# A graph layer's second linear product made twice, added from PSUM, with the experts' rows stored during the norm

## Chip, cores and metric

One core of one Trainium2 chip runs the whole program. The metric is the time of one execution on the device, in microseconds (us), as the median of several executions. Engines: PE (TensorE; PEld are its weight loads), DVE (VectorE), ACT (ScalarE), POOL (GpSimd), SP (SyncE, which here only issues DMAs). Every engine works through its own instructions in order; they wait for each other on semaphores.

## What is computed

6250 nodes with 256 numbers each, and 100000 weighted edges. A two-layer graph convolution with batch norm, a residual and a relu is added to x; then a feed-forward layer of 8 experts, each node's two best by a softmax gate, is added too.

```python
def gcn_conv(x, src, dst, w, W, b, n):
    xw = x @ W
    ...
    out = jax.ops.segment_sum(xw[src] * norm[:, None], dst, num_segments=n)
    return out + b
...
    out = jax.nn.relu(gcn_conv(x, src, dst, w, W1, b1, n))
    out = gcn_conv(out, src, dst, w, W2, b2, n)
    mean = out.mean(axis=0)
    var = out.var(axis=0)
    out = (out - mean) * jax.lax.rsqrt(var + BN_EPS) * gamma + beta
    return jax.nn.relu(out + identity)
...
    logits = xf @ gate_w + gate_b
    probs = jax.nn.softmax(logits, axis=-1)
    top2_vals, top2_idx = jax.lax.top_k(probs, 2)
    ...
        h = jax.nn.gelu(xf @ w1 + bb1, approximate=False)
        y = h @ w2 + bb2
        return (acc + we[:, None] * y, None)
...
x = x + gnn(_layernorm(x))
x = x + ffn(_layernorm(x))
```

## The kernel before

The nodes lie as 49 tiles of 128 (NT), in 7 chunks of 7 tiles (NCH, CH). `X` holds 256 numbers per node and tile; `ACC`, seen as `acc[:, k, node]` with two halves k, holds the neighbours' sums with the features on the partitions.

**Aggregation.** For each layer POOL gathers edge rows from a table in device memory (L571), DVE builds selection matrices, PE multiplies (L1476, L1512) and DVE adds into `acc`. As soon as a tile's sum is whole, PE makes its linear product (`linear`, L1435: the tile of `acc` is the stationary operand, W1 or W2 moves, two matmuls per tile, each two records in the trace). In layer 2 DVE's `finish` (L1035) multiplies the PSUM tile by `dinv`, adds the bias less a shift, and writes the rows over the same tile of `acc`; sums (L1043) and squares (ACT L719, DVE L1053) gather for the batch norm.

**Norm stage.** PE adds up both sums over the partitions (L1556), DVE and ACT make mean and scale (ACT's root is L742), and `bet` becomes the remaining shift. Then follow the 7 chunks. ACT writes the layer-normed input of a chunk into one half of `ring` (`norm_x`, L729), one chunk ahead; POOL adds `bet` to each tile (L592) and multiplies four tiles of `acc` by the scale (L587, `SCALED`); DVE multiplies the others (L1177), adds `acc` to the ring (L1182), takes relu and residual into `X` (L1185), and makes mean and variance of each row (L1188, L1192). With L1195 it hands the variance to ACT, which takes the root (L747); DVE ends the chunk with the inverse and the shifted mean (L1199). ACT normalises the chunk's rows into `acc` (L752), PE turns them (`turn_normed`, L1577) into PSUM, ACT copies the turned tiles back to `acc` (`copy_turned`, L736), and PE multiplies them with the gate's weights (`gate`, L1583). ACT copies chunk c only after its root of chunk c+1. SP stores a chunk's `X` to the output as soon as its statistics are done (L484).

**Choice and slots.** DVE makes softmax and the two best experts (from L1212 on), which sets `choice` (L1241), the ranks and the experts' ends (L1264). ACT normalises all rows once more into a two-chunk buffer `XN` (`expert_rows`, L766), POOL copies four numbers of the choice per node to the end of each row (L604), and SP stores each chunk of 260-number rows to `rows_for_experts` (L494). POOL then makes the expert of every tile of slots (L609 to L613). In 14 steps of three rotating buffers (HOTS) DVE builds one-hot matrices (L1291, L1293), ACT multiplies the places in (`places`, L772), DVE in every third step (L1297) and POOL in the others (L620) multiplies the tile numbers in, and PE adds up (L1608) the node of every slot, which DVE reads from L1303 on.

**Experts.** 105 tiles of slots: POOL gathers rows (L634), PE makes both products (L1634, L1642), ACT and DVE the functions, and POOL adds the results to the output (L646).

The order of the work is the order of the program on each engine; in the norm stage PE's is, for each chunk, seven `turn_normed` and then seven `gate`.

## Time and profile before

| | us |
|---|---|
| median of 3 executions (2787.96 to 2801.54) | 2788.39 |
| the profiled execution, its own time | 2796.21 |
| its span, first to last instruction | 2794.4 |
| norm stage, 2202.6 to 2288.4 of the span | 85.8 |
| last chunk's turning and gate, 2288.4 to 2301.0 | 12.6 |
| softmax and choice, 2301.0 to 2312.1 | 11.1 |
| ranks, row stores and slots, 2312.1 to 2373.8 | 61.7 |
| experts, 2373.8 to 2794.4 | 420.6 |

| engine | busy us | share of the span |
|---|---|---|
| PE | 2082.9 | 75% |
| DVE | 898.8 | 32% |
| ACT | 395.7 | 14% |
| POOL | 1696.5 | 61% |

The shares are means over stages with different limits, so they tell little about one stage. For that the time line of an engine is of use: each line gives a start, a duration, the instruction, and in brackets how long the engine stood idle before and what ended that. Instructions of one kind in a row are merged (xN), and their duration is then that of the group. The granted clock is that of PE, 1.00 for 2.4 GHz and 0.50 for 1.2 GHz.

### The profile page before, as it was taken

The page shows a single profiled execution, that of the slowest core. Times are in us where ns is not written, and L with a number is a line of the kernel's source. Part 1 is how long each engine was busy: PE and PEld are TensorE (multiplying, and loading weights), DVE is VectorE, ACT ScalarE, POOL GpSimd, SP SyncE. Part 2 cuts the span into 40 slices and gives each one's busy share as a digit, 9 for nine tenths or more (in the row PEclk, how much of TensorE's full clock was granted, in tenths as well). Part 3 has the DMA queues.
Part 4 walks back from the last instruction along what each step waited for, and adds up shares of the span by engine and source line. Part 5 has one row for each costly group of instructions (what it writes and reads, how often), then busy time and mean ns, then how long its engine had stood idle before and what let it go on. Part 6 is the DMA issues. An engine that isn't in the chain of part 4 may idle for free.

```text
span 2794.4 us, 33767 instructions
## 1 busy us (share of the span) xinstructions
PE 2082.9 (75%) x10594; PEld 1516.5 (54%) x10595; DVE 898.8 (32%) x2676; ACT 395.7 (14%) x1060; POOL 1696.5 (61%) x1679
## 2 busy tenths in 40 slices
PE   0354249788888877776787888888887473899998
PEld 0251024455555556665455555555555372799997
DVE  7970001121212113332122222222223587233332
ACT  1610000000000000110000000000000366344443
POOL 2887732466666666665666566665556554566665
PEclk9985569998998997777898899998989655899999
DMA  9992113454544543334454444444446313688886
GB/s 320 336 312 89 27 53 116 133 166 149 165 150 144 166 132 104 117 115 125 132 168 151 136 153 156 145 149 136 143 142 210 103 66 124 164 211 209 211 212 137
DMA packets 263542, 431.40 MB, mean 154 GB/s; under 512 B 38800, under 2 KB 147023, under 8 KB 263279
## 3 DMA queue, kind: packets, MB, share of 16 engines
q1 hardware_dynamic: 180591, 253.79, 27.7%
q0 software_dynamic: 81088, 173.80, 23.7%
q10 hardware_dynamic: 1728, 2.13, 0.2%
q8 instruction: 70, 1.15, 0.2%
q14 instruction: 65, 0.53, 0.1%
HBM read 339.36 MB, written 91.16 MB: 154 GB/s over the span
## 4 chain that ended last, share of the span: by engine, by line
PE 51%; another core or an unknown queue 17%; issue 16%; DVE 12%; DMA 2%; POOL 1%; ACT 1%; DVEq 1%; SPq 0%; POOLq 0%; ACTq 0%
PE psum L1476 18%; PE psum L1512 15%; PE psum L1634 6%; PE psum L1642 6%; PE psum L1435 4%; DVE arena L1091 3%; DMA out_dram<-ACC 1%; PE psum L1625 1%; DVE edge_cols L1182 1%; PE psum L1466 1%; DVE stats L1188 1%; DVE ACC L895 1%; DVE X L1185 1%; PE psum L1424 0%
## 5 line engine op out<-in xcount | busy, mean ns | idle before, releaser
L571 POOL DMA_INDIRECT arena<-conv_rows,edge_cols x1120 | 1063.1, 949 | 732.4 <-issue 338.5
L1476 PE MATMUL psum<-arena,X 128*128 128x512 f32 x1568 | 840.5, 659 | 185.9 <-issue 147.4
L1512 PEld LDWEIGHTS psum<-arena 128*128 128x128 f32 x4480 | 636.2, 208 | 409.6 <-issue 397.6
L1512 PE MATMUL psum<-arena 128*128 128x128 f32 x4480 | 673.9, 294 | 218.0 <-issue 204.9
L1476 PEld LDWEIGHTS psum<-arena,X 128*128 128x128 f32 x1568 | 302.8, 211 | 467.4 <-issue 456.6
L1115 DVE TENSOR_TENSOR ACC<-ACC,psum 128x256 f32 x80 | 33.6, 421 | 912.0 <-PE psum L1512 478.9
L556 POOL DMA_INDIRECT pair_weights<-scale_b,mean_b x224 | 252.1, 1125 | 117.4 <-issue 68.0
L1091 DVE TENSOR_SCALAR arena<-iota,edge_cols 128x128 f32<-128x128 f32 x1120 | 294.3, 368 | 6.1 <-issue 6.0
L646 POOL DMA_INDIRECT out_dram<-ACC x105 | 166.3, 1583 | 109.3 <-DMA out_dram<-ACC 79.9
L1634 PE MATMUL psum<-ACC,arena 128*128 128x128 f32 x1680 | 208.1, 277 | 0.2 <-DVE ACC L1324 0.2
L1634 PEld LDWEIGHTS psum<-ACC,arena 128*128 128x128 f32 x1680 | 199.3, 194 | 0.6 <-issue 0.6
L1642 PE MATMUL psum<-arena,ACC 128*128 x840 | 198.7, 380 | 0.3 <-ACT ACC L789 0.3
L709 ACT ACTIVATE X<-tmp,dinv 128x256 f32<-128x256 f32 x49 | 24.8, 508 | 1084.4 <-issue 911.0
L1642 PEld LDWEIGHTS psum<-arena,ACC 128*128 128x128 f32 x840 | 151.5, 190 | 16.9 <-issue 0.6
L719 ACT ACTIVATE ln<-ACC 128x256 f32<-128x256 f32 x49 | 20.4, 417 | 866.4 <-issue 644.2
L789 ACT ACTIVATE ACC<-psum,b1e 128x128 f32<-128x128 f32 x420 | 120.1, 369 | 110.7 <-issue 66.8
L1342 DVE TENSOR_TENSOR ACC<-psum,b2e 128x256 f32<-128x256 f32 x105 | 44.6, 425 | 251.6 <-PE psum L1642 171.8
L634 POOL DMA_INDIRECT ACC<-rows_for_experts,ACC x105 | 103.4, 984 | 35.7 <-issue 28.0
L1083 DVE COPY ACC<-psum 128x512 f32<-128x512 f32 (+1 forms) x25 | 15.9, 674 | 228.4 <-remote 126.6
L1395 PE MATMUL psum<-ACC,arena 128*128 128x6 bf16 x784 | 56.2, 202 | 34.9 <-DVE arena L962 30.2
L1435 PE MATMUL psum<-W1g,ACC 128*128 128x256 f32 x196 | 63.4, 444 | 15.6 <-DVE ACC L1106 9.7
L1395 PEld LDWEIGHTS psum<-ACC,arena 128*128 128x128 bf16 x784 | 51.5, 158 | 39.6 <-DVE arena L962 39.6
(284 smaller groups left out, 1377.9 us busy)
## 6 DMA issues: line engine op xcount, KB each, us to landing
arena<-pair_weights SPq DMA_DIRECT2D x329, 256.0 KB
arena<-in_L_ffn_W_dram SPq DMA_DIRECT2D x113, 512.0 KB, 8.4
pair_weights<-zeros SPq DMA_DIRECT2D x4, 12544.0 KB, 41.9
arena<-conv_rows,edge_cols POOLq DMA_INDIRECT x1120
arena<-pair_weights SPq DMA_DIRECT2D x9, 1792.0 KB
conv_rows<-X SPq DMA_DIRECT2D x14, 896.0 KB
X<-in_x_dram SPq DMA_DIRECT2D x12, 896.0 KB
rows_for_experts<-ACC SPq DMA_DIRECT2D x7, 910.0 KB, 4.4
```

Of the source, the lines that this page charges most:

```text
L556: pool.indirect_dma_start(pairs, bass.IndirectOffsetOnAxis(cell_i[:, t:t + 1], 0), cell_w[:, t:t + 1], None).then_inc(paired[b], 16)
L571: pool.indirect_dma_start(G[:, n * D:(n + 1) * D], None, y_tab[layer], bass.IndirectOffsetOnAxis(srcT[:, t:t + 1], 0)).then_inc(gathered[n ...
L634: pool.indirect_dma_start(xs[:, u * DX:(u + 1) * DX], None, rows_x, bass.IndirectOffsetOnAxis(slot_i[:, n:n + 1], 0)).then_inc(xs_in[u // ...
L646: pool.indirect_dma_start(out, bass.IndirectOffsetOnAxis(slot_i[:, n:n + 1], 0), ys[:, u * D:(u + 1) * D], None, bounds_check=N - 1, oob_i ...
L789: ins = a.activation(hT[:, slot * H + c * P:slot * H + (c + 1) * P], psum[:, 2 + slot, c * P:(c + 1) * P], ACT.Gelu, bias=b1e[:, bass.ds(e ...
L1091: v.tensor_scalar(S[:, n * P:(n + 1) * P], iota[:, 0:P], dst_rel[:, t:t + 1], wT[:, t:t + 1], ALU.is_equal, ALU.mult).then_inc(s_ready, 1)
L1395: ins = m.matmul(bank(2 + h, 6 * DQ)[:, r * 6:(r + 1) * 6], hot[:, :, j], w_group[:, (q * GT + j) * 6:(q * GT + j + 1) * 6], start=(j == 0 ...
L1435: ins = m.matmul(bank(4 + n % 2, D), acc[:, k, t * P:(t + 1) * P], W[:, k * D:(k + 1) * D], start=(k == 0), stop=(k == KC - 1))
L1476: ins = m.matmul(bank(6 + c, BW), X[:, t * D + c * P:t * D + (c + 1) * P], table, start=(t == 0), stop=(t == NT - 1))
L1512: ins = m.matmul(bank(2 * (k % 2) + c, P), G[:, n * D + c * P:n * D + (c + 1) * P], S[:, n * P:(n + 1) * P], start=(j == 0), stop=(j == GT ...
L1634: ins = m.matmul(psum[:, 2 + s, c * P:(c + 1) * P], w1s[:, s4 * KC * H + k * H + c * P:s4 * KC * H + k * H + (c + 1) * P], xsT[:, s * D + ...
L1642: ins = m.matmul(bank(4 + s, D), hT[:, s * H + c * P:s * H + (c + 1) * P], w2e[:, bass.ds(e * (HC * D) + c * D, D)], start=(c == 0), stop= ...
```

## The change

Layer 2's products are no longer kept. `finish` writes each product into one of two row buffers (`z_row`), from which sums and squares are taken, and `acc` keeps the neighbours' sums. In the norm stage DVE multiplies W2 by the scale once, and PE makes the product of every tile again (`conv`) into six places in three banks of PSUM (0, 1, 6). DVE multiplies each by `dinv` and adds it to the normalised input in one instruction per tile, and the scaling of `acc` on DVE and POOL and the addition of `acc` go. The shift takes in the bias (`mean_b` is now bias less mean). The normalised inputs have buffers in `arena` too and run three chunks ahead (AHEAD). The turned tiles share banks two by two, and ACT copies two at a time.

The normalised rows that ACT writes into `acc` are stored to `rows_for_experts` from there, two stores of 128-number pieces per chunk, behind the chunk's output store on SP's queue; `copy_turned`, which overwrites them, waits for that. The choice's four columns go out in one store of 16-byte pieces. `expert_rows`, `XN` and POOL's copies go. POOL's tile numbers in every third step (c % 3 == 2) move to ACT, as seven instructions.

PE, from the end of the batch norm's sums to the gate of chunk 1, before (`ident` turns, `gw` is the gate):

```order
L1556 MATMUL psum<-ln,not_pad 128x256
L1577 MATMUL psum<-ident,ACC 128x128 x14
L1583 MATMUL psum<-gw,ACC 128x8 x14
L1577 MATMUL psum<-ident,ACC 128x128 x14
L1583 MATMUL psum<-gw,ACC 128x8 x14
L1577 MATMUL psum<-ident,ACC 128x128 x14
```

and now (`W2g` is the product, 14 matmuls a chunk):

```order
L1546 MATMUL psum<-ln,not_pad 128x256
L1586 MATMUL psum<-W2g,ACC 128x256 x28
L1567 MATMUL psum<-ident,ACC 128x128 x14
L1575 MATMUL psum<-gw,ACC 128x8 x14
L1586 MATMUL psum<-W2g,ACC 128x256 x14
L1567 MATMUL psum<-ident,ACC 128x128 x14
L1575 MATMUL psum<-gw,ACC 128x8 x14
```

The products of chunks 0 and 1 stand ahead of the first turning, and that of chunk 2 between the gate of chunk 0 and the turning of chunk 1; so on to chunk 6.

ACT, from layer 2's squares to the first normalised rows, before (writes of `rstd`, `nmr` inputs to `edge_cols` are `norm_x`, `ln<-scale_b` is the batch norm's root):

```order
L719 ACTIVATE ln<-ACC 128x256 x49
L729 ACTIVATE edge_cols<-X,nmr,rstd 128x256 x7
L742 ACTIVATE ln<-scale_b 128x256
L729 ACTIVATE edge_cols<-X,nmr,rstd 128x256 x7
L747 ACTIVATE rstd<-rstd 128x7
L752 ACTIVATE ACC<-X,nmr,rstd 128x2x128 x7
```

and now:

```order
L723 ACTIVATE ln<-edge_cols 128x256 x49
L735 ACTIVATE edge_cols<-X,nmr,rstd 128x256 x7
L735 ACTIVATE arena<-X,nmr,rstd 128x256 x14
L751 ACTIVATE ln<-scale_b 128x256
L755 ACTIVATE rstd<-rstd 128x7
L760 ACTIVATE ACC<-X,nmr,rstd 128x2x128 x7
```

Three chunks of `norm_x` stand ahead of the root, where one stood.

ACT, from the softmax's exponential to the end of the slot steps, before (`place` marks L772):

```order
L758 ACT_TABLE_LOAD
L758 ACTIVATE ACC<-ACC 128x392
L766 ACTIVATE ACC<-X,nmr,rstd 128x256 x35
L772 ACTIVATE ACC<-ACC,place 128x7x105 x3
L766 ACTIVATE ACC<-X,nmr,rstd 128x256 x7
L772 ACTIVATE ACC<-ACC,place 128x7x105 x3
L766 ACTIVATE ACC<-X,nmr,rstd 128x256 x7
L772 ACTIVATE ACC<-ACC,place 128x7x105 x8
```

and now, its first rows (two more such pairs and two products follow):

```order
L766 ACT_TABLE_LOAD
L766 ACTIVATE ACC<-ACC 128x392
L772 ACTIVATE ACC<-ACC,place 128x7x105 x3
L775 ACTIVATE ACC<-ACC 128x105 x7
L772 ACTIVATE ACC<-ACC,place 128x7x105 x3
L775 ACTIVATE ACC<-ACC 128x105 x7
L772 ACTIVATE ACC<-ACC,place 128x7x105 x3
```

The 49 rows of `expert_rows` are gone from ahead of and between the products, and seven small instructions stand behind every third product.

```diff
+        AHEAD = 3
...
-        def slot(n):
-            return ring[:, n * D:(n + 1) * D]
+        def norms(c):
+
+            at = (1, 2, 3, 0, 1, 0, 1)[c] * CH * D
+            return (ring if c in (0, NCH - 2, NCH - 1) else arena)[:, at:at + CH * D]
+
+        def slot(q):
+            return norms(q // CH)[:, q % CH * D:(q % CH + 1) * D]
...
+        def conv_of(j):
+            return psum[:, (0, 1, 6)[j // 2 % 3], j % 2 * D:(j % 2 + 1) * D]
...
-                for c in range(NCH):
-                    sp.wait_ge(xn_ready, CH * (c + 1))
-                    sp.wait_ge(choice_in, c + 1)
-                    r0 = (c % 2) * CH * DX
-                    sp.dma_start(rows_of(rows_x, c), tile3(XN[:, r0:r0 + CH * DX])).then_inc(xn_stored[c % 2], 16)
+                    sp.wait_ge(n_ready, CH * (c + 1))
+                    for k in range(KC):
+                        sp.dma_start(rows_of(rows_x, c)[:, :, k * P:(k + 1) * P],
+                                     tile3(acc[:, k, c * CH * P:(c + 1) * CH * P])).then_inc(xn_stored[c % 2], 16)
+                sp.wait_ge(choice_set, 1)
+                sp.dma_start(rows_x[0:NP, D:DX].rearrange("(t p) d -> p t d", p=P), tile3(choice, NT)).then_inc(choice_in, 16)
...
-                pool.wait_ge(bn_set, 1)
-                for c in range(NCH):
-                    for t in range(c * CH, c * CH + SCALED if c else 0):
-                        rows = acc[:, :, t * P:(t + 1) * P]
-                        g.tensor_tensor(rows, rows, scale_b[:, :].rearrange("p (c n) -> p c n", c=KC),
-                                        ALU.mult).then_inc(lb_ready, 1)
-                    for j in range(CH):
-                        pool.wait_ge(ln_ready, c * CH + j + 1)
-                        a = slot(c % 2 * CH + j)
-                        g.tensor_tensor(a, a, bet[:, :], ALU.add).then_inc(lb_ready, 1)
+                pool.wait_ge(bn_set, 2)
+                for q in range(NT):
+                    pool.wait_ge(ln_ready, q + 1)
+                    g.tensor_tensor(slot(q), slot(q), bet[:, :], ALU.add).then_inc(lb_ready, 1)
...
-                pool.wait_ge(choice_set, 1)
-                for c in range(NCH):
-                    if c >= 2:
-                        pool.wait_ge(xn_stored[c % 2], 16 * (c // 2))
-                    g.tensor_copy(tile3(XN[:, (c % 2) * CH * DX:(c % 2 + 1) * CH * DX])[:, :, D:DX],
-                                  choice[:, 4 * CH * c:4 * CH * (c + 1)].rearrange("p (t k) -> p t k", k=4)
-                                  ).then_inc(choice_in, 1)
...
-                for c in range(2 * NCH):
-                    if c % HOTS == 0:
-                        continue
+                for c in range(1, 2 * NCH, HOTS):
...
-                                 acc[:, :, t * P:(t + 1) * P], ACT.Square).then_inc(sq_ready, 1)
+                                 z_row(i).rearrange("p (c n) -> p c n", c=KC), ACT.Square).then_inc(sq_ready, 1)
...
+                    act.wait_ge(xn_stored[c % 2], 32 * (c // 2 + 1))
+                    for j in range(0, CH, 2):
+                        q, n = c * CH + j, min(2, CH - j)
+                        act.wait_ge(n_turned, q + n)
+                        a.activation(acc[:, :, q * P:(q + n) * P].rearrange("p c (t n) -> p c t n", n=P),
+                                     turned_pair(j, n).rearrange("p (t c n) -> p c t n", c=KC, n=P),
+                                     ACT.Copy).then_inc(n_copied, n)
...
-                norm_x(0)
+                for c in range(AHEAD):
+                    norm_x(c)
                 act.wait_ge(var_set, 3)
                 a.activation(sd_b, scale_b[:, :], ACT.Sqrt).then_inc(sd_set, 1)
-                norm_x(1)
...
-                    if c + 2 < NCH:
-                        norm_x(c + 2)
+                    if c + AHEAD < NCH:
+                        norm_x(c + AHEAD)
...
-                def expert_rows(c):
-                    if c >= 2:
-                        act.wait_ge(xn_stored[c % 2], 16 * (c // 2))
-                    for j in range(CH):
-                        n, t = (c % 2) * CH + j, CH * c + j
-                        a.activation(XN[:, n * DX:n * DX + D], X[:, t * D:(t + 1) * D], ACT.Identity,
-                                     bias=nmr[:, t:t + 1], scale=rstd[:, t:t + 1]).then_inc(xn_ready, 1)
...
-                for c in range(NCH - 2):
-                    expert_rows(c)
+                    ins = a.activation(node[:, :, 0], at.rearrange("p n t -> p t n"), ACT.Copy, scale=place[:, 0:1])
+                    if c % HOTS == 2:
+                        for t in range(CH):
+                            ins = a.activation(node[:, t, 1], at[:, :, t], ACT.Copy, scale=float(c % NCH * CH + t + 1))
+                    ins.then_inc(hot_place, 1)
+
                 for c in range(2 * NCH):
                     places(c)
-                    if c in (2, 5):
-                        expert_rows(NCH - 2 + c // 3)
...
                         shifted = b2g[:, :] if i == 0 else b2_shifted[:, :]
-                        v.scalar_tensor_tensor(out=out_rows, in0=bank(4 + n % 2, D).rearrange("p (c n) -> p c n", c=KC),
-                                               scalar=dinv[:, t:t + 1],
-                                               in1=shifted.rearrange("p (c n) -> p c n", c=KC),
-                                               op0=ALU.mult, op1=ALU.add).then_inc(lin_used, 1)
+                        v.scalar_tensor_tensor(out=z_row(i), in0=bank(4 + n % 2, D), scalar=dinv[:, t:t + 1],
+                                               in1=shifted, op0=ALU.mult, op1=ALU.add).then_inc(lin_used, 1)
...
+                chain(v.tensor_tensor(mean_b[:, :], b2_shifted[:, :], mean_z[:, :], ALU.subtract))
                 dve.wait_ge(sd_set, 3)
                 chain(v.reciprocal(scale_b[:, :], sd_b))
                 chain(v.tensor_tensor(scale_b[:, :], scale_b[:, :], gam[:, :], ALU.mult))
+                W2 = W2g[:, :].rearrange("p (c d) -> p c d", c=KC)
+                v.tensor_tensor(W2, W2, scale_b[:, :].unsqueeze(1).broadcast_to([P, KC, D]), ALU.mult).then_inc(bn_set, 1)
                 chain(v.tensor_tensor(mean_b[:, :], mean_b[:, :], scale_b[:, :], ALU.mult))
-                v.tensor_tensor(bet[:, :], bet[:, :], mean_b[:, :], ALU.subtract).then_inc(bn_set, 1)
+                v.tensor_tensor(bet[:, :], bet[:, :], mean_b[:, :], ALU.add).then_inc(bn_set, 1)
...
                 for c in range(NCH):
-                    n0 = c % 2 * CH * D
-                    l3 = tile3(ring[:, n0:n0 + CH * D])
-                    conv = [acc[:, k, c * CH * P:(c + 1) * CH * P].rearrange("p (t n) -> p t n", n=P) for k in range(KC)]
-                    own = SCALED if c else 0
-                    for k in range(KC):
-                        ins = v.tensor_tensor(conv[k][:, own:], conv[k][:, own:], scale_b[:, k * P:(k + 1) * P].unsqueeze(1).broadcast_to(
-                            [P, CH - own, P]), ALU.mult)
-                    chain(ins)
-                    dve.wait_ge(lb_ready, CH * (c + 1) + SCALED * c)
-                    for k in range(KC):
-                        ins = v.tensor_tensor(l3[:, :, k * P:(k + 1) * P], l3[:, :, k * P:(k + 1) * P], conv[k], ALU.add)
-                    chain(ins)
+                    for j in range(CH):
+                        q = c * CH + j
+                        dve.wait_ge(lb_ready, q + 1)
+                        dve.wait_ge(conv_ready, min(q + 2 - j % 2, (c + 1) * CH))
+                        v.scalar_tensor_tensor(out=slot(q), in0=conv_of(j), scalar=dinv[:, q:q + 1], in1=slot(q),
+                                               op0=ALU.mult, op1=ALU.add).then_inc(conv_used, 1)
+                    dve.wait_ge(conv_used, CH * (c + 1))
                     xc = X[:, c * CH * D:(c + 1) * CH * D]
-                    chain(v.scalar_tensor_tensor(out=xc, in0=ring[:, n0:n0 + CH * D], scalar=0.0, in1=xc,
+                    chain(v.scalar_tensor_tensor(out=xc, in0=norms(c), scalar=0.0, in1=xc,
...
-                for j in range(CH):
-                    q = (NCH - 1) * CH + j
-                    dve.wait_ge(n_turned, q + 1)
-                    v.tensor_copy(acc[:, :, q * P:(q + 1) * P], turned(j).rearrange("p (c n) -> p c n", c=KC)
-                                  ).then_inc(n_copied, 1)
+                for j in range(0, CH, 2):
+                    n = min(2, CH - j)
+                    dve.wait_ge(n_turned, (NCH - 1) * CH + j + n)
+                    v.tensor_copy(last_turned[:, j * D:(j + n) * D], turned_pair(j, n)).then_inc(n_copied, n)
                 dve.wait_ge(logit_done, 1)
+                for n in range(2):
+                    dve.wait_ge(xn_stored[n], 32 * SLOT_CH[n])
...
                     pe.wait_ge(n_copied, q + 1)
+                    at = (q - (NCH - 1) * CH) * D
                     for k in range(KC):
-                        m.matmul(bank(2, T8)[:, q * NX:(q + 1) * NX], acc[:, k, q * P:(q + 1) * P],
+                        rows = acc[:, k, q * P:(q + 1) * P] if at < 0 else last_turned[:, at + k * P:at + (k + 1) * P]
+                        m.matmul(bank(2, T8)[:, q * NX:(q + 1) * NX], rows,
                                  gw[:, k * NX:(k + 1) * NX], start=(k == 0), stop=(k == KC - 1))

+                def conv(c):
+                    for j in range(CH):
+                        q = c * CH + j
+                        if j == CH - 1:
+                            pe.wait_ge(conv_used, c * CH + 2)
+                        elif c and j % 2 == 0:
+                            pe.wait_ge(conv_used, c * CH if j == 0 else (c - 1) * CH + j + 2)
+                        for k in range(KC):
+                            ins = m.matmul(conv_of(j), acc[:, k, q * P:(q + 1) * P], W2g[:, k * D:(k + 1) * D],
+                                           start=(k == 0), stop=(k == KC - 1))
+                        ins.then_inc(conv_ready, 1)
+
+                pe.wait_ge(bn_set, 1)
+                conv(0)
                 for c in range(NCH):
+                    if c + 1 < NCH:
+                        conv(c + 1)
...
                 for c in range(2 * NCH):
                     pe.wait_ge(hot_ready, c + 1 + c // HOTS + 1)
                     pe.wait_ge(hot_place, c + 1)
-                    if c % HOTS:
-                        pe.wait_ge(hot_tile, c - c // HOTS)
+                    if c % HOTS == 1:
+                        pe.wait_ge(hot_tile, c // HOTS + 1)
```

## Rows read from the trace of the kernel before

**Rows 1.** Stages: start:end, us, busy PE, PEld, DVE, ACT, POOL, clock, DMA.

```profile
2202.60:2288.40 85.80, 48.26 (x227) 44.76 (x227) 78.13 (x175) 49.62 (x123) 71.14 (x73) 0.53 0.20 68
...
2312.10:2373.80 61.70, 21.97 (x104) 14.94 (x104) 43.29 (x82) 37.25 (x49) 29.53 (x30) 0.53 0.42 140
```

**Rows 2.** Time line of DVE, norm: start us, us, engine line op operands.

```profile
2221.47 3.04 DVE L1182 TENSOR_TENSOR edge_cols<-edge_cols,ACC 128x896 f32<-128x896 f32 x2
...
2230.13 0.18 DVE L1195 TENSOR_SCALAR rstd<-mv 128x7 f32<-128x7 f32 x1
...
2231.03 0.65 DVE L1199 SCALAR_TENSOR_TENSOR nmr<-mv,rstd 128x7 f32<-128x7 f32 x1
...
2280.07 2.09 DVE L1182 TENSOR_TENSOR edge_cols<-edge_cols,ACC 128x896 f32<-128x896 f32 x2
...
2282.20 2.03 DVE L1185 SCALAR_TENSOR_TENSOR X<-edge_cols,X 128x1792 f32<-128x1792 f32 x1
...
2287.37 0.17 DVE L1195 TENSOR_SCALAR rstd<-mv 128x7 f32<-128x7 f32 x1
```

**Rows 3.** Time line of ACT over the same stretch.

```profile
2189.86 3.53 ACT L729 ACTIVATE edge_cols<-X,nmr,rstd 128x256 f32<-128x256 f32 x7
...
2198.94 0.42 ACT L742 ACTIVATE ln<-scale_b 128x256 f32<-128x256 f32 x1 [5.55 <-DVE dscr L1163]
...
2230.34 0.21 ACT L747 ACTIVATE rstd<-rstd 128x7 f32<-128x7 f32 x1 [3.96 <-DVE rstd L1195]
...
2230.46 2.01 ACT L736 ACTIVATE ACC<-psum 128x256 f32<-128x256 f32 x7
...
2232.31 3.57 ACT L752 ACTIVATE ACC<-X,nmr,rstd 128x256 f32<-128x256 f32 x7
```

**Rows 4.** Time line of PE there: gate of chunk 0, gate of chunk 5.

```profile
2230.88 6.14 PE L1583 MATMUL psum<-gw,ACC 128*128 128x8 f32 x28 [7.20 <-ACT ACC L736]
...
2288.11 3.91 PE L1583 MATMUL psum<-gw,ACC 128*128 128x8 f32 x28 [0.70 <-ACT ACC L736]
```

**Rows 5.** Chain of work: one tile's linear product at either clock level.

```profile
2142.95 0.87 PE psum L1435 x4
...
2179.41 1.71 PE psum L1435 x4
```

**Rows 6.** Time line of DVE: a PSUM tile scaled, and a row added.

```profile
2187.84 0.47 DVE L1035 SCALAR_TENSOR_TENSOR ACC<-psum,dinv,mean_b 128x256 f32<-128x256 f32 x1
```

**Rows 7.** One-us slices, columns as rows 1: work resumes, clock rises, twice.

```profile
2380.00:2381.00 1.00, 0.70 (x4) 0.71 (x4) 0.00 (x1) 0.00 (x0) 0.86 (x1) 0.50 0.48 133
...
2386.00:2387.00 1.00, 1.00 (x10) 1.00 (x10) 0.73 (x4) 0.99 (x2) 0.00 (x0) 0.92 0.12 37
...
2420.00:2421.00 1.00, 0.37 (x2) 0.37 (x3) 0.00 (x0) 0.00 (x0) 0.69 (x2) 0.65 0.99 156
...
2423.00:2424.00 1.00, 1.00 (x8) 1.00 (x7) 0.00 (x0) 0.00 (x0) 0.70 (x2) 0.65 0.69 109
```

**Rows 8.** Time line of DVE after the choice.

```profile
2323.59 0.15 DVE L1264 COPY dscr<-zeros 128x1 f32<-128x1 f32 x1
...
2330.48 0.60 DVE L1291 TENSOR_TENSOR ACC<-tmp,ACC 128x735 bf16<-128x735 bf16 x1 [0.23 <-DVE ACC L1283]
...
2373.85 0.33 DVE L1303 TENSOR_SCALAR ACC<-psum,spare 128x105 f32<-128x105 f32 x1 [3.42 <-PE psum L1611]
```

**Rows 9.** Time line of POOL (GpSimd) there.

```profile
2332.75 0.21 POOL L604 COPY ACC<-ACC 128x28 f32<-128x28 f32 x1 [4.13 <-DMA rows_for_experts<-ACC]
...
2342.99 0.27 POOL L613 CAST ACC<-ACC 128x105 int32<-128x105 f32 x1
```

**Rows 10.** Groups of ACT there, by shape: count, busy us, mean ns, idle.

```profile
L772 ACT ACTIVATE ACC<-ACC,place 128x735 bf16<-128x735 bf16 x14 | 20.0, 1458 | 16.4 <-DVE ACC L1291 16.4
```

**Rows 11.** DMA queues, 260 to 330 us: packets, MB, share of 16 engines.

```profile
q0 software_dynamic: 1792, 0.03, 1.9%
```

**Rows 12.** Line 494, the row stores: issue to landing.

```profile
DMA to landing us min/median/max: 4.2/4.4/6.7
```

56 lines of the change are left out of this document (26 added, 30 removed).

## Prediction, made before the changed kernel was run

> **What bounds the kernel now.** I read the busy table by stages first, then the engines' time lines inside the stage that changes, then the rows that price the new work. The change leaves the aggregation and the experts' loop as they are; it touches the norm stage (2202.6 to 2288.4 us, 85.8 us) and the choice of slots (2312.1 to 2373.8 us, 61.7 us). In the first DVE is busy 78.1 of 85.8 us, PE 48.3 at a granted clock of 0.53, so mostly on the lower of its two levels, 1.2 GHz; in the second no engine is near full [rows 1]. DVE sets the pace of the norm. I call V(c) the end of L1195, which hands chunk c's variance to ACT: V(1) is at 2230.31, V(6) at 2287.54, so five periods take 57.2 us, 11.4 each [rows 2]. PE waits in every period: after V(1) ACT takes a root and copies the turned tiles of chunk 0 (L736), and only then come the 28 gate matmul records of chunk 0 (L1583), 6.14 us from 2230.88 on [rows 3, 4]. So PE's queue is in order, and its gate step for chunk c cannot begin before V(c+1). Today nobody hurries for it, since DVE takes nothing from PE there. After the choice, GpSimd's copies of the choice wait for one row store after another (L604, the last at 2332.75), and its list of experts per tile ends at 2343.26 (L613); the slot loop begins on DVE at 2330.48 and its sum is read at 2373.85 [rows 8, 9].
>
> **The change part by part.** *DVE's chunk work.* Out go the scaling (L1177) and the addition (L1182, 3.04 us for two halves beside GpSimd, 2.09 alone) [rows 2]; in come seven additions of a PSUM tile, like L1035 at 0.47 [rows 6]: 7 x 0.47 = 3.3, with the gaps 3.4. From V(c) to the mean's last step is 1.4 (2230.31 to 2231.68), from the start of L1185 to V 5.4 (2282.20 to 2287.54) [rows 2]. By itself a DVE period would be 1.4 + 3.4 + 0.1 + 5.4 = 10.3 against 11.4. Whether seven such additions are slowed by GpSimd no row shows; the bounds are 0.47 each and, with L1182's ratio 3.04/2.09, 0.68, so 3.4 to 4.9; I take 3.4, since GpSimd loses its scaling and runs chunks ahead. The Trainium skill, "SBUF — State Buffer", section "Who interferes with whom", says that a DVE instruction with at most one SBUF input does not contend with GpSimd, one with two does. By that rule the step is 3.4, by the ratio of L1182's rows 4.9; the forecast doesn't feel it, since PE delivers later than either, but the third rival below would come out 5 x 1.5 = 7.5 us later.
>
> *PE's chunk work, and where it stands.* The product is made again: per tile four records, 0.87 us at the full clock, 1.71 at the lower level [rows 5], per chunk 6.1 or 12.0. The order of instructions puts the product of chunk c+2 behind the gate of chunk c. That gate waits for V(c+1), and DVE needs the product of chunk c+2 right after V(c+1). What was slack on PE becomes a chain. For the five periods from V(1) to V(6):
> root and first copy after V: 0.57 today (2230.31 to 2230.88) [rows 2, 4]; the copies now hold two tiles, for which I add half of 2.01/7 = 0.29 [rows 3] and round: 0.75;
> gate: 6.0 at the lower level (6.14 less what overlaps), 3.9 where the clock rose meanwhile (2288.11 on) [rows 4]; I take 6.0, because PE has been idle ahead of it;
> product: PE starts it on the lower level. At the head of the experts' loop work began in the slice 2380 to 2381 and the clock rose in 2386 to 2387; after a pause it began in 2420 to 2421 and the clock was back in 2423 to 2424 [rows 7], so 3 to 6 us of work; taking 4.4, 2.6 tiles pass at 1.71, the other 4.4 at 0.87: 8.25;
> last tile to DVE and its addition: 0.2 + 0.5; then 0.1 and 5.4.
> The period is 0.75 + 6.0 + 8.25 + 0.7 + 0.1 + 5.4 = 21.2. In it PE works some 17 us and pauses about 4, so each period starts on the lower level again. Five periods take 106 instead of 57.2: **+48.8 us**.
>
> *Before V(1).* ACT now normalises three chunks ahead of the root for the batch norm: 2189.86 + 3 x 3.5 = 2200.4 instead of 2198.94 [rows 3], +1.4 on the path. Multiplying W2 by the scale is one DVE instruction of 512 columns; bounds are 0.47 (256 columns, L1035) and 1.05 (896 columns, half of L1182 alone) [rows 2, 6], I take 0.7. The extra subtraction stands in the wait for the root (0.42 of L742) [rows 3] and costs nothing while that wait lasts, 0.4 without it. PE thus starts chunk 0's product near 2203.7 and is done 8.2 later; V(0) is near 2218.2; chunk 1's product was made meanwhile, so V(1) follows after 10.3, near 2228.5: **-1.8**.
>
> *Row stores in the norm.* ACT has chunk c's normalised rows some 5.7 us after V(c) (root 0.2, copies about 1.9, L752 3.6) [rows 3]. Two stores follow on SP's queue (one of that size lands after 4.2 to 6.7 today [rows 12]), and ACT's copy after V(c+1) waits for them. A 21 us period covers that; in an 11 us period it might add 1 to 2 us once, for chunk 0. SP holds these behind the output store of the same chunk, and nothing urgent is queued behind them.
>
> *Tail.* Today chunk 5's gate took 3.9 with a risen clock [rows 4]; after a pause it takes 6.0: **+2** (0 to 2.1).
>
> *After the choice.* GpSimd's list no longer waits for stores; it can start when DVE has set the ends, at 2323.6 [rows 8], and its 10.3 us (2332.96 to 2343.26) [rows 9] end near 2334, about when the second slot piece needs it. ACT becomes the longest: 14 products of 1.43 (20.0/14) [rows 10] plus 28 small ones of 105 columns, which nothing shows; bounds 0.21 (7 columns, L747) and 0.42 (256 columns, L742) [rows 3], together 25.9 to 31.8. With 0.65 ahead, 0.9 of waits and 2.2 for the last matmuls and the read-out, the loop takes 29.6 to 35.5 against 43.4 now (2330.48 to 2373.85) [rows 8]: -7.9 to -13.8, I take **-11**.
>
> *The choice columns* go out as 6272 runs of 16 bytes, with the first weight loads behind them on SP's queue. Bounds: 1792 packets that GpSimd scatters, 16 bytes each (0.03 MB), took 1.9% of 16 engines' 70 us, 11.9 ns each [rows 11], so 6272 on 16 engines 4.7 us; or today's row store, 896 runs of 1040 bytes in a median of 4.4 us [rows 12], seven times that, 31 us. The first gather comes some 52 us after the choice, so either end costs nothing; should small runs need twice the upper bound, 62 us, it would be 9 to 10. I take 0, nearer to the packet row because it is the one with runs of this size. The Trainium skill, "DMA: Bandwidth & Descriptors", section "Specifications", asks for 512 bytes or more for full rate, and says that less is read, modified and written. By that rule the store is slow for its bytes and the sum would move towards those 9; by the packet row it doesn't move.
>
> *Sum:* -1.8 + 48.8 + 2 - 11 = **+38.0**. Against the profiled execution (2796.21 for a span of 2794.4) that is 2834.2; that execution lies 7.8 over the median of 2788.39, so I state 2788.4 + 38.0 = **2826.4**.
>
> **The rivals.**
> *PE stays on the higher level.* The product keeps it busy enough through each pause. Gate 3.9, product 6.1: period 16.95, five 84.8, +27.6; tail 0: 27.6 - 1.8 - 11 = +14.8, **2803**. For it: the clock did rise at times in this stage (2288.11). Against: 0.53 on average [rows 1].
> *PE never leaves the lower level there.* Product 12.0: period 24.95, five 124.8, +67.6 - 1.8 + 2 - 11 = +56.8, **2845**. For it: that same 0.53. Against: dense work raised the clock within 6 us [rows 7].
> *The product is hidden, and the kernel gets faster.* If PE has chunk c+2's product ready at V(c+1), DVE's 10.3 is the period: 5 x 10.3 - 57.2 = -5.7, and -5.7 - 1.8 - 11 = -18.5, **2770**. It turns on the period alone: below 13.6 the change gains, at 11.2 it gains 0.5%. For it: PE pauses 7.20 us ahead of the gate today [rows 4], time enough for 6.1 us. Against: the gate stands in the queue ahead of the product.
> *The rows aren't there in time* (choice columns late, or weights behind them): +38 + 9, **2835**.
>
> **How the numbers follow.** Chances: forecast 0.62, higher level 0.13, lower level 0.12, hidden 0.06, late rows 0.07. The forecast's own bounds (clock rise after 3 to 6 us, so 7.6 to 9.1 for the product, five times; slot loop 7.9 to 13.8; W2 step, tail) give 2817 to 2834. The range reaches to the higher level's 2803 with a few us of room, and to the lower level's 2845: 2800 to 2846. About 0.5% (13.9 us) is what a measurement of this kernel can tell from no change. Faster by more: 0.06, the hidden product. Within: half of the higher-level case and some mixture with it, 0.14. Slower: 0.80.
>
> **What would show each step.** The additions' idle time on DVE should be ended by PE's product, some 12 us a period, and V to V should be near 21; the gate's first matmul should stand about 0.75 after V and the product right behind it, its first tiles at 1.7 us and its last at 0.9. The root of the batch norm should start near 2200.4. GpSimd's list should end before the third slot piece, and ACT should be busy through the slot loop. I am wrong if DVE's additions find their tiles ready, or if the period is under 14.

## The result, and the profile after

The changed kernel takes 2836.49 us (median of 10 runs, 2824.95 to 2842.20) against 2797.73 of the kernel before (median of 10, 2783.37 to 2808.99): a ratio of 1.0144, 95% interval 1.0119 to 1.0170, so 33 to 48 us more. The forecast was 38.0 us more, and 2826.4 for a base of 2788.4; on the base measured here the same difference gives 2835.7. The profiled execution has a span of 2830.7 us, 36.3 over that of the kernel before.

By terms (V(c) as ahead, the end of the step that hands chunk c's variance to ACT, L1186 now; "sums" is DVE's first read of the batch sums):

| stretch | before | after | moved | forecast |
|---|---|---|---|---|
| sums (2197.05, now 2198.63) to V(1) | 33.26 | 31.44 | -1.8 | -1.8 |
| V(1) to V(6), five periods | 57.23 | 104.42 | +47.2 | +48.8 |
| V(6) to the softmax's first step | 13.41 | 16.70 | +3.3 | +2 |
| softmax, choice, ranks up to the ends | 22.7 | 22.7 | 0 | 0 |
| ends (2323.66, now 2373.89) to the slots' sum | 50.19 | 38.89 | -11.3 | -11 |
| slots' sum to the last instruction | 420.55 | 417.92 | -2.6 | 0 |
| start to sums | 2197.05 | 2198.63 | +1.6 | 0 |

The last two are the stages that the change leaves as they were; the experts' loop took 418 to 421 us in the profiles of this study, whichever kernel, so its -2.6 says nothing.

The busy table by stages, norm and choice of slots (columns as in [rows 1]):

```profile
2202.60:2334.50 131.90, 95.05 (x420) 83.95 (x420) 65.53 (x198) 44.43 (x96) 36.00 (x49) 0.76 0.27 84
2362.30:2412.80 50.50, 21.60 (x104) 14.64 (x104) 39.75 (x83) 26.94 (x42) 19.05 (x19) 0.54 0.26 44
```

Answering to [rows 1]: the norm grew from 85.8 to 131.9 us while DVE's busy time in it fell from 78.1 to 65.5. DVE no longer sets the pace. The groups of DVE's additions in the norm, by shape (count, busy us, mean ns, idle before and what ended it), say who does:

```profile
L1172 DVE SCALAR_TENSOR_TENSOR arena<-psum,dinv,arena 128x256 f32<-128x256 f32 x28 | 12.1, 477 | 34.8 <-PE psum L1586 34.8
L1172 DVE SCALAR_TENSOR_TENSOR edge_cols<-psum,dinv,edge_cols 128x256 f32<-128x256 f32 x21 | 9.3, 480 | 28.4 <-PE psum L1586 28.4
```

34.8 + 28.4 = 63.2 us of idle time stand ahead of L1172, all of it ended by TensorE's product. The time line of DVE, answering to [rows 2, 8]:

```profile
2229.88 0.19 DVE L1186 TENSOR_SCALAR rstd<-mv 128x7 f32<-128x7 f32 x1
...
2251.98 0.17 DVE L1186 TENSOR_SCALAR rstd<-mv 128x7 f32<-128x7 f32 x1
...
2262.68 0.88 DVE L1172 SCALAR_TENSOR_TENSOR arena<-psum,dinv,arena 128x256 f32<-128x256 f32 x2 [9.63 <-PE psum L1586]
...
2266.12 1.35 DVE L1172 SCALAR_TENSOR_TENSOR arena<-psum,dinv,arena 128x256 f32<-128x256 f32 x3 [0.85 <-PE psum L1586]
...
2272.68 0.17 DVE L1186 TENSOR_SCALAR rstd<-mv 128x7 f32<-128x7 f32 x1
...
2334.32 0.17 DVE L1186 TENSOR_SCALAR rstd<-mv 128x7 f32<-128x7 f32 x1
...
2351.19 0.57 DVE L1203 TENSOR_TENSOR ACC<-psum,gb 128x392 f32<-128x392 f32 x1 [2.41 <-PE psum L1601]
...
2373.82 0.15 DVE L1256 COPY dscr<-zeros 128x1 f32<-128x1 f32 x1
```

and of PE (gate, product; the last row is the gate of chunk 5, answering to [rows 4]):

```profile
2252.93 6.14 PE L1575 MATMUL psum<-gw,ACC 128*128 128x8 f32 x28 [5.22 <-ACT ACC L743]
2258.93 7.95 PE L1586 MATMUL psum<-W2g,ACC 128*128 128x256 f32 x28
...
2335.27 6.14 PE L1575 MATMUL psum<-gw,ACC 128*128 128x8 f32 x28 [5.23 <-ACT ACC L743]
```

One period, from V(2) = 2252.15 to V(3) = 2272.85: 0.78 until the gate's first matmul, 6.00 until the product's, 7.95 until the product's end at 2266.88, 0.59 until the last addition's end (2267.47), 5.38 for the rest of DVE's work. The prediction had 0.75, 6.0, 8.25, 0.7 and 5.5. The clock in the next period, in slices of one microsecond (clock: third value from the end):

```profile
2273.00:2274.00 1.00, 0.37 (x2) 0.37 (x2) 0.54 (x3) 1.00 (x4) 0.00 (x0) 0.50 1.02 348
...
2281.00:2282.00 1.00, 1.00 (x4) 0.77 (x3) 0.00 (x0) 0.68 (x2) 1.00 (x2) 0.50 0.97 290
...
2283.00:2284.00 1.00, 1.00 (x6) 0.90 (x5) 0.73 (x2) 0.00 (x0) 0.64 (x1) 1.00 0.00 0
```

The gate and the product's first tiles run at 1.2 GHz, and the level rises within the product. ACT's time line, answering to [rows 3], has the late root for the batch norm and the one copy that waited for a row store:

```profile
2201.40 0.40 ACT L751 ACTIVATE ln<-scale_b 128x256 f32<-128x256 f32 x1
...
2231.38 1.85 ACT L743 ACTIVATE ACC<-psum 128x512 f32<-128x512 f32 x4 [1.06 <-DMA rows_for_experts<-ACC]
```

After the choice, GpSimd's list, ACT's groups in the slot loop, and the read of the slots' sum on DVE, answering to [rows 8 to 10]:

```profile
2374.08 0.57 POOL L614 TENSOR_SCALAR ACC<-tile_at,endx 128x105 f32<-128x105 f32 x1 [19.93 <-DVE dscr L1256]
...
2382.63 1.12 POOL L618 CAST ACC<-ACC 128x105 int32<-128x105 f32 x1
```

```profile
L772 ACT ACTIVATE ACC<-ACC,place 128x735 bf16<-128x735 bf16 x14 | 20.2, 1474 | 30.6 <-DVE ACC L1283 30.4
L775 ACT ACTIVATE ACC<-ACC 128x105 bf16<-128x105 bf16 x28 | 7.5, 351 | 0.0
```

```profile
2412.78 0.33 DVE L1295 TENSOR_SCALAR ACC<-psum,spare 128x105 f32<-128x105 f32 x1 [3.73 <-PE psum L1619]
```

GpSimd begins its list with the ends and is done at 2383.75, and ACT works 27.7 (20.2 + 7.5) of the 31.7 us from the first slot piece to the sum: 14 products of 1.47 and 28 small copies. The choice columns' store, issued at 2362.39, landed after

```profile
DMA to landing us min/median/max: 10.8/10.8/10.8
```

against a first gather at 2414.94, so it cost nothing.

### The profile page after: what moved, and what is told of

The parts are those of the page before. It is cut to its first block, busy times and chain, and to the rows that moved or that the text cites. A ratio compares the mean times of both kernels' runs of the same rounds, so it can differ in the third digit from the quotient of the medians.

```text
span 2830.7 us, 34169 instructions
## 1 busy us (share of the span) xinstructions
PE 2130.5 (75%) x10790; PEld 1555.5 (55%) x10791; DVE 881.0 (31%) x2696; ACT 377.4 (13%) x1021; POOL 1650.7 (58%) x1644
## 4 chain that ended last, share of the span: by engine, by line
PE 50%; another core or an unknown queue 17%; issue 12%; DVE 7%; SPq 7%; DMA 4%; ACT 1%; DVEq 0%; POOL 0%; POOLq 0%; ACTq 0%
PE psum L1466 18%; PE psum L1502 15%; PE psum L1642 5%; PE psum L1650 5%; PE psum L1427 3%; DVE arena L1084 3%; SPq L442 3%; DMA out_dram<-ACC 3%; SPq L433 2%; PE psum L1586 2%; PE psum L1575 1%; SPq L444 1%; PE psum L1633 1%; DMA arena<-pair_weights 1%
## 5 line engine op out<-in xcount | busy, mean ns | idle before, releaser
L723 ACT ACTIVATE ln<-edge_cols 128x256 f32<-128x256 f32 x49 | 20.5, 417 | 868.4 <-issue 583.0
```

## The experiments

Each ratio is against the kernel before, run on the same chip. The chips differ (the kernel before took 2830.83 us on that of the first four experiments, 2797.3 to 2797.5 on those of the others, the surplus ahead of the batch sums), so ratios and stretches are compared, not times.

**The product ahead of the gate.** My theory: a chain V(c+1), root, copies, gate(c), product(c+2), additions, V(c+2), made by the gate's place in PE's queue.

```diff
+                conv(1)
                 for c in range(NCH):
-                    if c + 1 < NCH:
-                        conv(c + 1)
                     lag = 2 if c == NCH - 1 else CH
                     for j in range(CH + lag):
+                        if j == CH and c + 2 < NCH:
+                            conv(c + 2)
                         if j < CH:
                             turn_normed(c, j)
```

> The changed kernel with one edit: TensorE issues the product of chunk c+2 ahead of the gate of chunk c instead of behind it. My theory (a chain through the gate: root, copy, gate, product, additions, 20.5 to 22 us from V to V): the product no longer waits for V(c+1), so the period falls to what one engine's own work needs. DVE by itself needs 10.3; TensorE needs gate, product and turn, 3.9 + 6.1 + 1.0 = 11.0 at the higher clock level, 6.1 + 7.9 + 1.7 = 15.7 with pauses. I expect 11 to 13, so five periods of 55 to 65 instead of 104.4: 39 to 49 us less than the changed kernel, between 10 below the kernel before and level with it. Rival 1 (TensorE's throughput on a low clock is the bound, the order doesn't matter): period 15.7 or more, at most 26 us less, at least 10 above the kernel before. Rival 2 (the additions wait for something else than the product): period stays at 20.5.

Ratio 0.9953 (0.9931 to 0.9975): faster than the kernel before. V(1) to V(6) takes 55.3 us, 11.05 a period, as the theory had it; the whole program is 13 us below the kernel before, a little past the expected 0 to 10. The five periods in the busy table, and a product and a gate on PE:

```profile
2264.00:2319.40 55.40, 53.50 (x335) 49.32 (x333) 46.40 (x141) 37.40 (x82) 18.24 (x24) 0.94 0.54 167
```

```profile
2284.15 6.21 PE L1586 MATMUL psum<-W2g,ACC 128*128 128x256 f32 x28
2290.20 3.19 PE L1575 MATMUL psum<-gw,ACC 128*128 128x8 f32 x28
```

The same instructions, none left out: PE is busy 53.5 of 55.4 us, the granted clock is 0.94, product and gate take 6.21 and 3.19. Of the 9.8 us that a period lost, 5.2 are PE's pause ahead of the gate, and 4.6 the clock (the gate took 6.14 and the product 7.90 before). The first rival is excluded (the period is under 15.7), and so is the second (it is not 20.5).

**Half a gate.** A dose on the chain; this kernel leaves out half of the gate's input columns, so its logits are other numbers:

```diff
-                    for k in range(KC):
+                    for k in range(1):
...
-                                 gw[:, k * NX:(k + 1) * NX], start=(k == 0), stop=(k == KC - 1))
+                                 gw[:, k * NX:(k + 1) * NX], start=True, stop=True)
```

> The changed kernel with half of the gate's matmuls left out (only the first 128 of 256 input columns are multiplied, so the logits and all that follows from them are other numbers; the work behind the gate is the same in size). If the gate stands whole on the chain, 14 records less of 0.22 us take 3.0 us from each period: 17.5 instead of 20.5, 15 us in five periods, and about 1 more in the tail, some 16 us in all. If the gate were beside the chain (the product alone is late), the period stays at 20.5 and only the tail gains its 1 us. If less work between pauses keeps the clock lower, the product takes up to 0.9 longer and the period is 18.4.

Ratio 1.0068 (1.0039 to 1.0098). V(1) to V(6) is 91.7, 18.3 a period: 2.55 less than in the changed kernel. PE's gate and product of one chunk:

```profile
2299.61 3.16 PE L1575 MATMUL psum<-gw,ACC 128*128 128x8 f32 x14 [5.23 <-ACT ACC L743]
2302.61 7.79 PE L1586 MATMUL psum<-W2g,ACC 128*128 128x256 f32 x28
```

The gate lost 2.98 (6.14 to 3.16). The five products averaged 8.54 (9.13, 8.27, 7.79, 9.24, 8.28) where they had averaged 7.90: 0.6 came back in the clock. So the whole gate stands on the chain, and the third case (18.4) is the one that came. The tail gained more than expected, 5.1 instead of 1 (16.70 to 11.59): 3.0 are the gate of chunk 5, which stands whole on that path, and the rest the halved gates of chunk 6 behind it.

**The other link.** PE's order as changed, but ACT copies a chunk's turned tiles before the next root:

```diff
                     a.activation(rstd[:, tiles], rstd[:, tiles], ACT.Sqrt).then_inc(sd_set, 1)
-                    if c:
-                        copy_turned(c - 1)
...
                         norm_x(c + AHEAD)
+                    if c < NCH - 1:
+                        copy_turned(c)
```

> The changed kernel with the other link of the chain cut: TensorE's order stays, but ACT copies the turned tiles of chunk c right after it has normalised that chunk, and not after the root of chunk c+1, so the gate of chunk c no longer waits for V(c+1). The gate then starts when chunk c's rows are stored and copied, about 12 us after V(c) (5.5 to the last normalised tile, 1 to issue, 4.7 to land, then the copies); product and additions of chunk c+2 follow, V(c+2) 28 to 32 us after V(c): period 14 to 16, so 24 to 34 us less than the changed kernel in five periods, and still 13 to 23 more than the kernel before. If the gate's wait for V(c+1) had not been the link, the period stays at 20.5.

Ratio 1.0034 (1.0009 to 1.0060). The periods are 22.4, 11.0, 20.2, 10.7 and 19.8, 84.1 in all, against 104.4: 20 less, somewhat under the expected 24 to 34. Two gates on PE:

```profile
2259.80 5.75 PE L1575 MATMUL psum<-gw,ACC 128*128 128x8 f32 x28 [4.55 <-ACT ACC L743]
...
2275.57 3.19 PE L1575 MATMUL psum<-gw,ACC 128*128 128x8 f32 x28
```

Every second gate finds its copies made (no idle time ahead of it, 3.19); the others still wait for ACT's copy 3.9 to 4.6 us. Ahead of the last of these, ACT's copy had itself stood 5.03 us behind a row store. The link through V(c+1) is confirmed; cutting it is worth 20 us of the five periods, where changing PE's order is worth 49.

**The second half of the change alone**, on the norm as before: rows stored in the norm, choice columns by themselves, list without wait, tile numbers on ACT.

```diff
-                    sp.wait_ge(xn_ready, CH * (c + 1))
-                    sp.wait_ge(choice_in, c + 1)
-                    sp.dma_start(rows_of(rows_x, c), tile3(XN[:, r0:r0 + CH * DX])).then_inc(xn_stored[c % 2], 16)
+                    sp.wait_ge(n_ready, CH * (c + 1))
+                    for k in range(KC):
+                        sp.dma_start(rows_of(rows_x, c)[:, :, k * P:(k + 1) * P],
+                                     tile3(acc[:, k, c * CH * P:(c + 1) * CH * P])).then_inc(xn_stored[c % 2], 16)
...
```

> The kernel before with the second half of the change alone: experts' rows stored from the normalised tiles during the norm, the choice columns stored by themselves, GpSimd's list without its wait for stores, and the tile numbers of every third slot piece on ACT; the norm's arithmetic stays as it was. By my terms the stage from the ends of the experts to the slots' sum falls from 50.2 to 38.9 us as in the changed kernel (11.3 less). The norm's period is 11.4 here, so the stores are less well covered: ACT's copy of a chunk's turned tiles waits for stores issued 6 to 8 us after V and landing 4.7 later, about 1 us after the next V; if that reaches DVE it costs 1 in each of six periods, if not nothing. So 5 to 11 us less than the kernel before, a ratio of 0.996 to 0.998. A rival: the row stores cost the norm as much as the slot stage gains (ratio 1.000 or above), and then the change had no gain to give anywhere.

Ratio 0.9984 (0.9960 to 1.0008): between 11 us less and 2 more, not to be told from no change, so the ratio alone does not exclude the rival of that expectation. The stretches do: V(1) to V(6) 57.20 (57.23 before), ends to slots' sum 38.74 (50.19 before, so 11.4 less, as in the changed kernel), V(6) to the softmax 17.04 (13.41 before, so 3.6 more). ACT's copy for chunk 5 and PE's gate of that chunk:

```profile
2325.33 2.04 ACT L728 ACTIVATE ACC<-psum 128x256 f32<-128x256 f32 x7 [1.29 <-DMA rows_for_experts<-ACC]
```

```profile
2325.76 6.14 PE L1569 MATMUL psum<-gw,ACC 128*128 128x8 f32 x28 [1.43 <-ACT ACC L728]
```

The store did not reach DVE in any of the five periods, but at the end nothing hides it: the copy waits 1.29 for it, and the gate behind it runs 6.14 instead of the 3.91 of [rows 4]. 11.4 - 3.6 = 7.8, a ratio of 0.9972, lies within the interval.

**Tile numbers back on GpSimd**, in the reordered kernel:

```diff
-                for c in range(1, 2 * NCH, HOTS):
+                for c in range(2 * NCH):
+                    if c % HOTS == 0:
+                        continue
...
-                    if c % HOTS == 2:
-                        for t in range(CH):
-                            ins = a.activation(node[:, t, 1], at[:, :, t], ACT.Copy, scale=float(c % NCH * CH + t + 1))
```

> The reordered kernel with the slot loop's tile numbers given back to GpSimd in two of three pieces, as before the change, so ACT has the 14 products alone. In the changed kernel the loop from the ends of the experts to the slots' sum takes 38.9 us, three pieces 6.07, and ACT is busy through it (4.38 for three products and 1.88 for seven small copies). If ACT is what sets that pace, three pieces fall to DVE's own 5.1 (3 x 1.27 + 1.28), about 4 us less in all: 35. If GpSimd slows DVE while both work (its instruction beside GpSimd took 1.19 instead of 0.59), a second GpSimd instruction adds another 0.6 and the pace is 6.3: 38.9 to 40. I hold the second for somewhat likelier.

Ratio 0.9969 (0.9948 to 0.9991). From the ends to the slots' sum 44.5 us, not 39 to 40 and not 35: both ideas were too kind. DVE and GpSimd in the slot loop:

```profile
2382.32 2.10 DVE L1282 TENSOR_TENSOR ACC<-tmp,ACC 128x735 bf16<-128x735 bf16 x1
...
2388.76 0.58 DVE L1282 TENSOR_TENSOR ACC<-tmp,ACC 128x735 bf16<-128x735 bf16 x1
...
2393.36 0.33 DVE L1294 TENSOR_SCALAR ACC<-psum,spare 128x105 f32<-128x105 f32 x1 [3.42 <-PE psum L1619]
```

```profile
2381.88 2.07 POOL L625 TENSOR_TENSOR ACC<-ACC 128x735 bf16<-128x735 bf16 x1 [2.85 <-DVE ACC L1282]
```

L1282 takes 0.58 with GpSimd quiet and 2.10 where GpSimd's product began first: it ends 0.47 after GpSimd's does (2383.95), so it was held until that one was done, not slowed by 0.6. Three pieces now take 7.55 us (6.07 in the changed kernel). The profiled execution is 24 us over this kernel's median, but it is late by then already (its batch sums start at 2219.30, those of the kernel with the other link cut, on the same chip, at 2195.85). Of the 11.3 us that the slot stage gained, 5.6 are the move of these products to ACT. The rest goes with the earlier list: in the kernel before, the slot matmuls had waited for GpSimd's first product, which stood behind that list (1.37 us in the changed kernel):

```profile
2345.04 1.41 PE L1608 MATMUL psum<-ACC 128*128 128x210 bf16 x7 [10.67 <-POOL ACC L620]
```

The Trainium skill, "SBUF — State Buffer", section "Who interferes with whom", says that a DVE instruction with two SBUF inputs contends with a GpSimd instruction that reads SBUF, that the ports the two engines share are an exclusive lock, and that the order of issue decides which of them is blocked. These rows agree: GpSimd's product began 0.44 ahead, and DVE's instruction took 2.10 for 0.58.

**The clock.** The prediction took each period to start at 1.2 GHz because PE pauses ahead of the gate. Idle matmuls in that pause test it:

```diff
+                        if j == CH and c < NCH - 1:
+                            for n in range(14):
+                                m.matmul(psum[:, 2, T8:T8 + 112], ident[:, :], ident[:, 0:112], start=True, stop=True)
                         if j >= lag:
```

> The changed kernel with 14 idle matmuls (28 records of 112 columns into unused columns of the logits' bank) ahead of each of the first six gates, in TensorE's pause of 5.2 us: it prices the clock. If the pause is what sends the granted clock back to the lower level, the gate takes 3.9 instead of 6.1 and the product 6.1 instead of 7.8 to 8.2: period near 17.0, five periods 85 instead of 104.4, about 19 us less than the changed kernel (near 2817 where that is at 2836). If the clock doesn't rise for such matmuls, gate and product stay as they are and the idle matmuls, which take some 6.2 us at the lower level, delay each gate by about 1: period 21.5, 5 us more. If the clock plays no part in the time of these instructions, no change in either.

Ratio 1.0118 (1.0073 to 1.0164), V(1) to V(6) 99.8: 4.6 less, not 19. One chunk on PE (idle matmuls, gate, product):

```profile
2306.63 3.28 PE L1601 MATMUL psum<-ident 128*128 128x112 f32 x28
2312.01 3.67 PE L1575 MATMUL psum<-gw,ACC 128*128 128x8 f32 x28 [2.11 <-ACT ACC L743]
2315.54 9.28 PE L1586 MATMUL psum<-W2g,ACC 128*128 128x256 f32 x28
```

The gate ran at the higher level for most of its 3.67 us, and the product, with no pause ahead, took 9.28. Two of the five gates took 5.9 and 6.1 all the same. With 22 idle matmuls the pause is filled but for 0.33 us:

> The changed kernel with 22 idle matmuls instead of 14 ahead of the gates, so that they fill the pause (44 records of 0.117 us at the higher level, 5.15 us, against 5.2). With 14 a pause of 2.1 us was left ahead of each gate, and the clock fell at the gate's start or during it, so the period was 20.0 and not 17.0. If that last pause did it, gate and product now run at the higher level: 3.2 to 3.9 and 6.1, period 16.3 to 17.0. If the clock falls with the gate itself, although nothing pauses, the period stays near 20.

V(1) to V(6) is 93.6 in the one execution there is, 18.7 a period: neither 17 nor 20. The gates took 3.3 to 4.3, the products 7.7 to 9.3; one of each:

```profile
2256.13 3.29 PE L1575 MATMUL psum<-gw,ACC 128*128 128x8 f32 x28 [0.33 <-ACT ACC L743]
2259.28 7.98 PE L1586 MATMUL psum<-W2g,ACC 128*128 128x256 f32 x28
```

Three slices at the end of that gate (columns as above; PE busy is the value behind the length, the clock the third from the end):

```profile
2258.00:2259.00 1.00, 1.00 (x11) 1.00 (x10) 0.00 (x0) 1.00 (x3) 0.00 (x0) 1.00 0.06 18
2259.00:2260.00 1.00, 1.00 (x7) 0.95 (x7) 0.00 (x0) 1.00 (x3) 0.00 (x0) 0.90 0.00 0
2260.00:2261.00 1.00, 1.00 (x3) 0.80 (x3) 0.00 (x0) 1.00 (x3) 0.00 (x0) 0.50 0.00 0
```

PE is busy without a gap, and the clock goes from 1.00 to 0.50 all the same, as the gate's records (28 of 8 columns) end and the product begins. The reordered kernel shows it without idle matmuls: PE is busy 1.00 in every slice from 2267 on, and behind a gate, while the next tiles are turned, the clock falls:

```profile
2293.00:2294.00 1.00, 1.00 (x11) 1.00 (x11) 0.97 (x4) 1.00 (x4) 1.00 (x2) 1.00 1.03 282
2294.00:2295.00 1.00, 1.00 (x8) 1.00 (x7) 1.00 (x4) 0.58 (x2) 1.00 (x3) 0.61 1.04 290
2295.00:2296.00 1.00, 1.00 (x5) 0.91 (x4) 0.97 (x10) 0.00 (x0) 1.00 (x2) 0.50 0.29 82
```

Then wide records (112 columns) were put between the gate's, in the kernel with 22 idle matmuls:

```diff
+                    for k in range(KC if at < 0 else 0):
+                        m.matmul(psum[:, 2, T8:T8 + 112], acc[:, k, q * P:(q + 1) * P], ident[:, 0:112], start=True, stop=True)
```

> What lowers TensorE's clock, now that filling the pause did not keep it up: with 22 idle matmuls ahead of the gates the gate ran at the higher level (3.3 to 4.3), but the clock fell at its end and the product took 7.7 to 9.3. This kernel adds, behind each tile's gate, two idle matmuls with the same weights and 112 columns, so that half the records of the gate's stretch are wide; the stretch grows from 3.3 to 6.4 us at the higher level (12 at the lower). If the gate's narrow records (8 columns, each behind a weight load) are what lowers the clock, it now stays up through gate and product: product 6.1 to 6.4. If the clock falls after the long pauseless stretch whatever the records are, the product again takes 7.7 to 9.3. The time as a whole says little here (the idle work costs 3 us a period).

Two of the five products behind them, in the one execution there is:

```profile
2274.07 6.22 PE L1588 MATMUL psum<-W2g,ACC 128*128 128x256 f32 x28
...
2315.78 8.10 PE L1588 MATMUL psum<-W2g,ACC 128*128 128x256 f32 x28
```

Four took 6.22 (the first row is one of them), each behind a stretch of 6.3 us in which gate and idle records alternate; in the fifth (last row) the clock fell within that stretch, at about 2309, and the product took 8.10. So the pause, which my prediction named, shows in the gate's level (6.14 behind it, 3.3 to 4.3 with it filled) and does not decide the product's: with nothing but the gate's records ahead of it the product began at the lower level, with wide ones between them it mostly did not. What exactly lowers the clock stays open: in the reordered kernel gates of 3.19 stand between products, and the clock fell behind two of five of them. The four periods with such a product are 19.3 to 19.8 (the fifth is 24.3), with 3.0 of idle work in each, so by my estimate the higher level would give about 16.4: the 16.95 of the rival was nearly right, but no kernel here got there by filling the pause.

**Towards a better kernel.** The reordered kernel with ACT two chunks ahead instead of three, and the last chunk's tiles in seven banks:

```diff
-        AHEAD = 3
+        AHEAD = 2
...
+            if c == NCH - 1:
+                return bank((0, 1, 3, 4, 5, 6, 7)[j], D)
```

> The reordered kernel (product of chunk c+2 ahead of the gate of chunk c) with two small terms taken back: ACT normalises two chunks ahead of the root for the batch norm instead of three (DVE waited 1.09 us for that root, so about 0.9 less before V(1)), and the last chunk's turned tiles go to seven PSUM banks and are copied one by one as in the kernel before (the stretch from the end of chunk 5's gate to the softmax was 9.93 with pairs, 9.08 before: 0.85 less). Some 1.7 us less than the reordered kernel in its stages, so a ratio of 0.993 to 0.996 to the kernel before. If the shorter lead makes a later chunk wait for its normalised input, the periods grow above 11.05 and the gain is lost.

Ratio 0.9938 (0.9915 to 0.9960). Its interval overlaps that of the reordered kernel, so only the stretches tell the two apart. Sums to V(1) 28.72 (29.67 reordered, 33.26 before): the 0.95 came, but not from where I expected it. DVE waits 0.22 us for the root in both profiles; what fell is V(0) to V(1), from 9.95 to 9.05, and there DVE's last step of chunk 0 (L1190, here L1192) took 0.64 while GpSimd still added to the inputs of chunk 2, and 0.17 where, with the shorter lead, it had none to add; a wait of 0.34 for PE's last tile is gone too. V(1) to V(6) is 53.6, so no chunk waits for its input. The end of chunk 5's gate to the softmax 8.9 (9.8 reordered): the 0.85 came too, but that gate ran at 6.14 instead of 4.88, so the tail gained nothing. Filling the pause ahead of that one gate:

> The best kernel so far (reordered, with two small terms taken back) with 8 idle matmuls ahead of the gate of chunk 5, where TensorE pauses 1.75 us and the gate then runs at the lower level (6.14). The 16 records take 1.9 us at the higher level. By the run with the pause filled, the gate behind such work takes 3.3 to 4.3: 2 to 3 us less between V(6) and the softmax (15.85 now), and a ratio to the kernel before of 0.992 to 0.995. If the lower level is reached anyway, no change in that stretch.

Ratio 0.9937 (0.9915 to 0.9960); idle matmuls and gate on PE:

```profile
2291.17 1.94 PE L1603 MATMUL psum<-ident 128*128 128x112 f32 x16
2293.49 3.29 PE L1576 MATMUL psum<-gw,ACC 128*128 128x8 f32 x28 [0.38 <-ACT ACC L745]
```

V(6) to the softmax 12.27 instead of 15.85, 3.6 less; but its profiled periods summed to 56.9, with two of 12.6 and 13.5, and the ratios of the two kernels cannot be told apart. Either is some 17 us faster than the kernel before and, by the ratios, 57 faster than the changed one.

## Why the prediction was right, and where it was not

**The chain: right, part by part.** Forecast 21.2 a period, measured 20.9 (22.08, 20.70, 20.60, 20.53, 20.51), with every member within 0.3 in the period shown; in the first, the gate began 1.96 after V(1) instead of 0.75 (see the row stores). The reordering shows the cause: the same work in another order takes 11.05. Half a gate took 2.55 of its 2.98 from a period, the clock taking the rest back, and the earlier copies took 20 us where 24 to 34 were expected. By stretches the whole is +37.4 for +38.0; that it comes so near is luck in part, since the chain's 1.6 less and the tail's 1.3 more offset each other.

**Before V(1): right in sum, in part by luck**, -1.8 for -1.8. From the sums to the first product it was 6.26 for 6.65, the product took 9.36 for 8.2, and V(0) to V(1) 9.51 for 10.3: three misses that cancel. The root for the batch norm started 10.31 after ACT's first normalisation (2191.09 to 2201.40) against 9.08 before, +1.2 for the forecast 1.4; the W2 step was 0.69 for 0.7. In the reordered kernel's profile DVE waits 0.22 for that root and not 1.09, so the longer lead does not cost the same each time.

**DVE's additions: right.** Seven in a row, with their tiles ready, took 2.83 us (forecast 3.3), and 0.44 each both beside GpSimd and without it. Additions (L1172) and the residual step (L1176) on DVE, one of each while GpSimd's additions of 2210.51 to 2221.89 ran, one with GpSimd quiet:

```profile
2211.77 0.88 DVE L1172 SCALAR_TENSOR_TENSOR edge_cols<-psum,dinv,edge_cols 128x256 f32<-128x256 f32 x2 [1.74 <-PE psum L1586]
...
2214.88 2.34 DVE L1176 SCALAR_TENSOR_TENSOR X<-edge_cols,X 128x1792 f32<-128x1792 f32 x1
...
2243.70 0.88 DVE L1172 SCALAR_TENSOR_TENSOR arena<-psum,dinv,arena 128x256 f32<-128x256 f32 x2 [0.92 <-PE psum L1586]
...
2246.80 2.02 DVE L1176 SCALAR_TENSOR_TENSOR X<-arena,X 128x1792 f32<-128x1792 f32 x1
```

```profile
2210.51 11.38 POOL L605 TENSOR_TENSOR arena<-arena,bet 128x256 f32<-128x256 f32 x14
```

The rule of the Trainium skill, "SBUF — State Buffer", section "Who interferes with whom", that was weighed against the ratio of L1182 holds here: one SBUF input, no contention. L1176, with two, took 2.34 beside GpSimd and 2.02 without.

**Row stores: half right.** I had them covered by a 21 us period. But the first, V(0) to V(1), is 9.51 (DVE alone), and there ACT's copy waited 1.06 for the store: the first of the five periods is 22.08. That is the "1 to 2 once, for chunk 0" that I set aside.

**Tail: the step was mis-sized**, +3.3 for +2 (outside its bounds of 0 to 2.1). The gate of chunk 5 did run at the lower level (+2.2); I missed that the last tiles are now turned and copied in pairs of one bank, which added 0.85 behind that gate, and 0.2 for the first copy of two tiles.

**After the choice: right in size**, -11.3 for -11, loop 31.7 for 29.6 to 35.5, small copies of 0.27 each where seven follow one another (1.88 a group) for 0.21 to 0.42. What the prediction did not see is that half of it comes from taking GpSimd's reads away from DVE.

**The choice columns: right that they cost nothing**, 41.7 us before the first gather; the landing time of 10.8 us is over twice the packet row's 4.7 and a third of the other bound. 98 KB in 10.8 us is 9 GB/s (a row store of 448 KB landed after a median of 4.7 us), so the store is slow for its bytes, as the Trainium skill, "DMA: Bandwidth & Descriptors", section "Specifications", has it for runs under 512 bytes; nothing waited for it.

**The reason for the low clock: right for the gate, not enough for the product.** "Because PE has been idle ahead of it" holds for the gate: 6.14 in every period of the changed kernel, 3.3 to 4.3 with the pause filled. "Pauses about 4, so each period starts on the lower level again" gave the right time for the product (7.8 to 8.2 for 8.25) for a reason that is at most one of two: with the pause filled it still took 7.7 to 9.3. Which one acts in the changed kernel, where pause and gate both stand ahead of the product, is not shown. The Trainium skill, "TensorE: Matmul & The Clock Gate", section "HAM oscillation — how this bites in real kernels", puts a fall of the clock down to gaps in the matmul work; the slices of the reordered kernel show a fall at 2294 with PE busy throughout since 2267, and the measurement decides.

**The rivals.** The hidden product was priced at 18.5 us less than before; the reordered kernel with its small terms taken back is there (0.9938, 17 less, period 10.7 for 10.3). It failed for the reason given against it, the gate ahead of the product in the queue. The higher level did not come (gates of 6.14), nor the lower one throughout (products of 7.8 to 8.2, not 12), nor late rows. One sum in that paragraph is uneven: the threshold of 13.6 us a period holds the tail's +2 and the 11.2 for 0.5% does not; with it, it is 10.8.

## What to carry to other kernels

When a change makes an engine's result needed that was slack before, look at what stands ahead of it in that engine's queue: here one step that waits for the next chunk turned two engines' parallel work into a chain, and moving one call past it, with nothing else changed, turned 1.4% slower into 0.5% faster. An instruction on GpSimd can cost time on DVE too: giving one of GpSimd's two products in three pieces to ACT took three pieces from 7.55 to 6.07 us, the length of one such stall (2.10 less 0.58), and 5.6 off a stage of 44.5. Price what a copy or store waits for at both ends of a loop too: in the middle it was hidden, behind the last chunk it was not.

## What the runs showed that I had not expected

The granted clock fell from 1.00 to 0.50 in a stretch in which PE was busy throughout (2258 to 2261 with the pause filled, 2294 in the reordered kernel after 27 us without a gap), and came back within the product. And cutting ACT's link of the chain made periods alternate, 22, 11, 20, 11, 20: the chain then runs over two chunks, so every second one finds its copies made.
